# The tail of a sixteen-layer scan kernel with tokens on partitions, and its token lists made during the shared expert

**Profiler page.** How to read it: one execution, slowest core, us unless ns; L and a number is a source line. 1 busy time by engine, 2 the same in 40 slices (tenths; PEclk the granted TensorE clock), 3 DMA queues, 4 the chain that set the end, 5 groups by cost and what they waited for, 6 DMA issues and landing times. The chain is left out here.

```text
span 13472.1 us, 200925 instructions
## 1 busy us (share of the span) xinstructions
PE 12055.9 (89%) x53560; PEld 6552.2 (49%) x53560; DVE 12559.0 (93%) x7301; ACT 11225.6 (83%) x23472; POOL 12295.6 (91%) x3794
## 2 busy tenths in 40 slices
PE   7888899898989888988988888888898998898899
PEld 5444444444444444444444444444444444444776
DVE  4999999999999999999999999999999999999543
ACT  4988888898888989898998989898988989898311
POOL 3999999999999999999999999999999999999033
PEclk8999999999999999999999999999999999999889
DMA  4555555555555555555555555555555555555122
GB/s 131 161 168 160 167 162 162 167 166 168 163 167 160 165 161 162 166 162 167 163 173 161 169 162 159 166 162 166 161 166 162 165 164 168 165 166 164 43 61 69
DMA packets 794048, 2095.45 MB, mean 156 GB/s; under 512 B 97637, under 2 KB 382501, under 8 KB 791841
## 3 DMA queue, kind: packets, MB, share of 16 engines
q1 hardware_dynamic: 697360, 1689.33, 36.1%
q0 software_dynamic: 95808, 403.86, 15.3%
q10 hardware_dynamic: 720, 0.55, 0.0%
HBM read 1419.42 MB, written 288.73 MB: 127 GB/s over the span
## 5 line engine op out<-in xcount | busy, mean ns | idle before, releaser
L986 POOL TENSOR_TENSOR dbu<-dtu_rep,b_rep 128x1944 f32<-128x1944 f32 x2055 | 9328.6, 4778 | 72.3 <-DMA dtu_rep<-dtu_rows 72.3
L924 DVE TENSOR_TENSOR_SCAN h<-ps,dbu 128x972 f32<-128x972 f32 x4105 | 8668.5, 2160 | 174.9 <-POOL dbu L986 125.1
L702 ACT ACTIVATE ps<-dt_rep,A_cur 128x323 f32<-128x323 f32 x12315 | 5874.4, 520 | 825.9 <-DVE h L924 775.3
L519 PE MATMUL ps<-h,fold 128*32 128x486 f32 x16408 | 3785.8, 582 | 357.9 <-DVE h L932 246.3
L932 DVE TENSOR_TENSOR h<-h,ps 128x1944 f32<-128x1944 f32 (+1 forms) x1795 | 3336.3, 1870 | 52.3 <-PE ps L506 25.6
L995 POOL TENSOR_TENSOR h<-h,c_rep 128x972 f32<-128x972 f32 (+1 forms) x769 | 2712.4, 3527 | 1.7 <-DVE h L924 1.2
L519 PEld LDWEIGHTS ps<-h,fold 128*32 128x32 f32 x16408 | 783.7, 110 | 2331.6 <-issue 1628.9
L603 PE MATMUL ps<-u_raw,w_cv 128*128 128x162 f32 (+7 forms) x8256 | 1800.8, 371 | 2.6 <-ACT terms L746 1.3
L603 PEld LDWEIGHTS ps<-u_raw,w_cv 128*128 128x128 f32 x8256 | 1358.5, 190 | 547.5 <-issue 206.2
L552 PE MATMUL ps<-x_norm,w_z 96*128 96x324 f32 (+1 forms) x4128 | 1053.8, 401 | 279.9 <-ACT x_norm L792 238.0
L590 PE MATMUL ps<-x_norm,w_u 96*128 96x324 f32 (+1 forms) x4144 | 994.7, 383 | 232.0 <-ACT x_R L733 228.3
(11 more groups left out here) (189 smaller groups left out, 11801.6 us busy)
## 6 DMA issues: line engine op xcount, KB each, us to landing
dt_rep<-dt_rows SPq DMA_DIRECT2D x1028, 486.0 KB, 5.2
dtu_rep<-dtu_rows SPq DMA_DIRECT2D x1028, 486.0 KB, 5.2
sums<-terms POOLq DMA_DIRECT2D x258, 972.0 KB, 6.7
b_rep<-b_rows SPq DMA_DIRECT2D x1030, 162.0 KB, 3.5
sums<-sums POOLq DMA_DIRECT2D x258, 486.0 KB, 4.7
dt_rows<-sums SPq DMA_DIRECT2D x258, 486.0 KB, 2.9
dtu_rows<-terms SPq DMA_DIRECT2D x258, 486.0 KB, 3.2
c_rep<-b_rows SPq DMA_DIRECT2D x771, 162.0 KB, 5.5
```

Source lines behind the costliest of these rows:

```text
L519: mm = pe.matmul(y_ps[32 * r:32 * r + 32, half, :], fold[:, :], flat(h, step)[:, half * YW:(half + 1) * YW], start=(s < NR), stop=(s == la ...
L702: ins = act.activation(decay[s % 2][:, it * L + 1:(it + 1) * L], dt_rep[:, s % NR, it, 1:L], ACT.Exp, scale=A_cur[:, it * N + s:it * N + s ...
L924: dve.tensor_tensor_scan(flat(h, s), decay[s % 2], flat(dbu, s), 0.0, ALU.mult, ALU.add).then_inc(s_scan, 1)
L986: pool.tensor_tensor(steps(dbu, s, 2), steps(dtu_rep, r, 2), each(b_rep[:, q, :], 2), ALU.mult).then_inc(s_dbu, 1)
```

**Timings so far.**

- median of 3: 13458.04 us
- lowest, highest: 13453.06, 13474.92 us
- the profiled execution: 13473.85 us, span 13472.1 us
- busy over the span: PE, PEld, DVE, ACT, POOL: 89%, 49%, 93%, 83%, 91%
- stages of the tail, from the span's start: scores 12432 to 12583, shared 12583 to 12777.5, place 12777.5 to 12859, experts from 12859

**Reference program.**

```python
h = tok(x, W, b)                      # patches of 16 images times W: 196 tokens each
h = concatenate([h, txt], axis=1)     # (16, 324, 192): 5184 tokens of 192 channels
h = h + attn(layernorm(h))            # 16 Mamba layers, then rmsnorm(out, final_norm_w)
h = h + ffn(layernorm(h))
def ffn(hidden_states, gate_weight, Wg, Wu, Wd, Ws_g, Ws_u, Ws_d):
    x = hidden_states.reshape(n, d)
    scores = sigmoid(x @ gate_weight.T)
    topk_score, topk_ids = top_k(scores.T, capacity)          # 16 experts, 648 tokens each
    xg = x[topk_ids]
    out = einsum('ecf,edf->ecd', silu(xg @ Wg.T) * (xg @ Wu.T), Wd) * topk_score[..., None]
    y = zeros((n, d)).at[topk_ids.reshape(-1)].add(out.reshape(-1, d))
    return y + silu(hidden_states @ Ws_g.T) * (hidden_states @ Ws_u.T) @ Ws_d.T
```

**Modification.** The head stores `h_rows` with tokens on partitions, from copies that VectorE makes of the turned tile. In the tail the residual add goes to GpSimd, the norm's mean and variance are taken along the free axis on VectorE, and `n_rows` is stored in the scores stage. The shared stage drops the matmuls with `two` and the turning back of `nrm`; it runs two bit trials per step for 15 steps, and VectorE adds the stream when it evicts. From step 30 on one expert's list is made per step: VectorE makes the wide factor `at_lo`, GpSimd the narrow one `put`, TensorE multiplies them. The first two experts' weights are loaded and their rows gathered in this stage too. `place_tokens` is gone, and there are two buffers of each factor where there were three.

```diff
+                def store(b):
+                    sp.wait_ge(s_kept, b + 1)
+                    sp.dma_start(h_rows[:, b * ROW:(b + 1) * ROW], h_tok[b % 2][:, :, :].rearrange("p c d -> p (c d)")
+                                 ).then_inc(s_st[b % 2], 16)
...
+                def keep_rows(b):
+                    wait(dve, s_st[b % 2], 16 * (b // 2))
+                    dve.tensor_copy(h_tok[b % 2][:, 0:2, :].rearrange("p c d -> p (c d)"), turned[:, 2 * (b % 2), 0:2 * H])
+                    dve.tensor_copy(h_tok[b % 2][:, 2, :], turned[:, 2 * (b % 2) + 1, 0:H]).then_inc(s_kept, 1)
...
                     if b < B:
                         measure(b)
+                        keep_rows(b)
...
-NH = 3
+NH = 2
...
+                def store(b):
+                    sp.wait_ge(s_nrm, b + 1)
+                    rows = n_rows[b * L:(b + 1) * L, :].rearrange("(s p) d -> p s d", p=TS)
+                    sp.dma_start(rows[:, :, 0:H], n_tok[b % GS][:, :, :]).then_inc(s_st[b % GS], 16)
+                    sp.dma_start(rows[:, :, H:256], n_tok[b % GS][:, :, 128:H]).then_inc(s_st[b % GS], 16)
...
+                def turn(b):
+                    pe.wait_ge(s_nrm, b + 1)
+                    wait(pe, s_ev, 2 * (b - 1))
...
-                for g in range(N_G + 1):
-                    b, p = GS * g, GS * (g - 1)
-                    for i in range(GS):
-                        if g > 0:
-                            gate(p + i)
-                        if g < N_G:
-                            flip(b + i)
-                    if g < N_G:
-                        for i in range(GS):
-                            sum_stream(b + i)
-                        for i in range(GS):
-                            sum_squares_n(b + i)
+                for b in range(B):
+                    turn(b)
+                    if b % GS > 0:
+                        gate(b - 1)
+                    if b % GS == GS - 1:
+                        gate(b)
...
+            @block.gpsimd
+            def _(pool):
+                for b in range(B):
+                    pool.wait_ge(s_scaled, b + 1)
+                    pool.wait_ge(s_h[b % RES], 16 * (b // RES + 1))
+                    pool.tensor_tensor(row(b), row(b), res[b % RES][:, :], ALU.add).then_inc(s_stream, 1)
...
+                squares(0)
+                for k in range(N_G + 3):
                     act.preload_act_table_set(LOG_SET)
-                    if last:
-                        for i in range(GS):
-                            log_n(GS * (g - 1) + i)
-                    if now:
-                        for i in range(GS):
-                            log_x(GS * g + i)
+                    if k < N_G:
+                        log_x(k)
+                    if 2 <= k < N_G + 2:
+                        log_n(k - 2)
                     act.preload_act_table_set(MAIN_SET)
-                    if last:
-                        for i in range(GS):
-                            root_n(GS * (g - 1) + i)
-                    if now:
-                        for i in range(GS):
-                            root_x(GS * g + i)
-                        for i in range(GS):
-                            scale_x(GS * g + i)
-                    for i in range(GS):
-                        if last:
-                            exp_gate(GS * (g - 1) + i)
-                    for i in range(GS):
-                        if now:
-                            square_n(GS * g + i)
-                act.mul(keep["two"][:, :], ident[0:HC, 0:HC], 2.0)
+                    if k < N_G:
+                        root_x(k)
+                    if 2 <= k < N_G + 2:
+                        root_n(k - 2)
+                    if k + 1 < N_G:
+                        squares(k + 1)
+                    if 2 <= k < N_G + 2:
+                        for b in range(GS * (k - 2), GS * (k - 1)):
+                            evict(b)
+                            if b > GS * (k - 2):
+                                exp_gate(b - 1)
+                        exp_gate(GS * (k - 1) - 1)
...
+                def scale(b):
+                    dve.wait_ge(s_rsx, b // GS + 1)
+                    for c in range(TPL):
+                        at = b * TPL + c
+                        ins = dve.scalar_tensor_tensor(out=piece(b, c), in0=piece(b, c), scalar=rs_x[:, at:at + 1],
+                                                       in1=fw[:, :], op0=ALU.mult, op1=ALU.mult)
+                    ins.then_inc(s_scaled, 1)
+
+                def measure(b):
+                    dve.wait_ge(s_stream, b + 1)
+                    wait(dve, s_mom, b - 1)
+                    for c in range(TPL):
+                        ins = dve.bn_stats(stats[b % 2][:, c, :], piece(b, c))
+                    ins.then_inc(s_stat, 1)
+                    dve.wait_ge(s_stat, b + 1)
+                    for c in range(TPL):
+                        ins = dve.bn_aggr(moments[:, b * TPL + c, :], stats[b % 2][:, c, :])
+                    ins.then_inc(s_mom, 1)
...
                 def normalise(b):
-                    dve.wait_ge(s_rsn, b + 1)
-                    dve.tensor_tensor(nrm[:, :, tokens(b)], nrm[:, :, tokens(b)],
-                                      rs_n[b % GS][:, :].unsqueeze(1).broadcast_to([HC, 2, L]), ALU.mult).then_inc(s_nrm, 1)
+                    dve.wait_ge(s_rsn, b // GS + 1)
+                    wait(dve, s_turn, 2 * (b - GS) + 2)
+                    wait(dve, s_st[b % GS], 32 * (b // GS))
+                    for c in range(TPL):
+                        at = b * TPL + c
+                        ins = dve.tensor_scalar(n_tok[b % GS][:, c, :], piece(b, c), moments[:, at, 0:1], rs_n[:, at:at + 1],
+                                                ALU.subtract, ALU.mult)
+                    ins.then_inc(s_nrm, 1)
...
+                for k in range(N_G + 2):
+                    if k < N_G:
+                        for b in range(GS * k, GS * (k + 1)):
+                            scale(b)
+                            if b > GS * k:
+                                measure(b - 1)
+                        measure(GS * (k + 1) - 1)
+                    if 1 <= k <= N_G:
+                        for b in range(GS * (k - 1), GS * k):
+                            normalise(b)
+                    if k > 1:
+                        sigmoid(k - 2)
...
+        HALF = ITER // 2
+        FIRST = HALF + 15
+        FREE = 2 * (3 * FE + EF * H) // ROW - 1
+        p_lists = ps[0:TS, 7, 0:E_N * SL * 5]
...
-                    wait(pe, s_cp, 2 * (k - 1))
-                    for c in range(2):
-                        pe.matmul(p_down[k % 2][:, c * HC:(c + 1) * HC], x_T[:, c, at:at + TS], two[:, :],
-                                  start=(c == 0), stop=False)
+                    wait(pe, s_cp, k - 1)
                     for it in range(SF):
-                        pe.matmul(p_down[k % 2], av[b % 2][:, it, s * TS:(s + 1) * TS], w_d[:, it, :],
-                                  start=False, stop=(it == SF - 1))
-                    for c in range(2):
-                        mm = pe.transpose(p_n[k % 2][:, c * HC:(c + 1) * HC], nrm[:, c, at:at + TS], ident[0:HC, 0:HC])
+                        mm = pe.matmul(p_down[k % 2], av[b % 2][:, it, s * TS:(s + 1) * TS], w_d[:, it, :],
+                                       start=(it == 0), stop=(it == SF - 1))
                     mm.then_inc(s_dn, 1)
...
+                def place(e):
+                    if e == 0:
+                        pe.wait_ge(s_tc, 2)
+                    pe.wait_ge(s_lo, e + 1)
+                    pe.wait_ge(s_put, e + 1)
+                    for j in range(TPC * CH):
+                        mm = pe.matmul(p_lists[:, e * 5 * SL:(e + 1) * 5 * SL], at_lo[e % NH][:, j // 2, :, j % 2],
+                                       put[e % NH][:, j // 2, :, :, j % 2].rearrange("p h v -> p (h v)"),
+                                       start=(j == 0), stop=(j == TPC * CH - 1))
+                    mm.then_inc(s_use, 1)
 
                 for k in range(STEPS + 3):
                     if k < STEPS:
                         gate_up(k)
+                    if k < HALF:
+                        count_above(2 * k)
                     chore(k)
                     if k >= 3:
                         down(k - 3)
+                    if k < HALF:
+                        count_above(2 * k + 1)
+                    if 0 <= k - FIRST - 1 < E_N:
+                        place(k - FIRST - 1)
...
+                def evict(k):
+                    b, s = k // 3, k % 3
+                    dve.wait_ge(s_dn, k + 1)
+                    if s == 0:
+                        wait(dve, s_ost[b % 2], 16 * (b // 2))
+                    at = b * ROW + s * H
+                    dve.scalar_tensor_tensor(out=o_tok[b % 2][:, s, :], in0=p_down[k % 2], scalar=0.5, in1=x_R[:, at:at + H],
+                                             op0=ALU.mult, op1=ALU.add).then_inc(s_cp, 1)
...
+                def spread(e):
```

(110 more changed lines are left out.)

296 lines of the change are left out of this document (95 added, 201 removed).

**Estimate beforehand.** Layers untouched; waits between engines set the scores, VectorE's chain the trials, GpSimd's narrow factors the lists. Scores -41, shared and lists -2, head +9 sum to -34: 13424 us, range 13385 to 13470, 0.57 faster by over 0.2%.

**Effect.** The kernel needs nearly the same time, 0.41% less.

| | before | after |
|---|---|---|
| median | 13461.62 us (5 runs, 13453.06 to 13478.30) | 13404.28 us (5 runs, 13401.50 to 13425.69) |
| ratio | | 0.9959, 95% interval 0.9946 to 0.9973 |
| the profiled execution's span | 13472.1 us | 13423.7 us |

The kernel is 0.41% faster. The medians are 57.3 us apart, the two profiled spans 48.4 us: the profiled execution of after was the slowest of its five. Stretches of the profiled execution of after, with the columns of the earlier trace rows: head, scores, the fifteen steps with two trials, the fifteen that follow, the steps with lists, from the lists to the experts' first transpose, the experts.

The account below looks back on a forecast made before the run.

Parts of the forecast that it names:

- Scores, point by point: Scores stage: no engine full, waits between them set it; seven rounds of 3 to 20 us, 110 us in all, 41 less.
- the sums, the scaling and the flips: Scores stage: sums by ones, ScalarE's scaling and flips go; two vector passes, a GpSimd add, two table loads come in.
- groups that overlap over three rounds: Scores stage: groups now overlap over three rounds, counted within the estimate of 110 us, 41 less.
- Trials and steps in between: Shared stage: fifteen two-trial steps at 5.2 us, bound by VectorE's chain, 78 us; fifteen more at 3.4, 51 us.
- the mis-sized term: Steps with lists: GpSimd's narrow product near 1.4 us, five 7 us, with stretching 8.5 us per expert, 136 us.
- GpSimd set the pace: Steps with lists: narrow factors on GpSimd set the pace, 8.5 us per expert beside VectorE's 2.85 us factor.
- The strongest way to the slow side: Steps with lists: GpSimd products cost 2 us or more, stand still; 72 us more, 13496 us; chance of slower 0.10.
- The merge: Trials to experts: 284 us against 194.5 + 81.5 + 10 for shared stage, place stage and experts' start, 2 less.
- From the lists to the experts: Between lists and experts: the last list, twelve gathers and the barrier add 19 us.
- Head: Head: copies lengthen VectorE's work between turns TensorE waits for, and the store follows them; 9 us more.

**Why the prediction was right, and where a term of it was not.**

The prediction was 13424 us, 34 us less than before, faster. The kernel went from 13461.62 to 13404.28 us (ratio 0.9959, interval 0.9946 to 0.9973), 57.3 us less, 23 more than forecast. The terms below are compared with the two profiled executions, which are 48.4 us apart; the 9 us between the two figures can't be placed in a stage.

**Main cause.** The stage that computes the router's scores went from 141.3 to 99.9 us, 41.4 less. From the first bit trial to the experts it is 19.5 us less (285.3 to 265.8), mainly by making the token lists beside the shared expert, as with the lists back in a stage of their own it took 279.5; the head, the layers and the experts took 12.5 us more together. The scores stage is shorter because, with tokens on partitions, the second norm's mean and variance no longer need TensorE's multiplications by a matrix of ones (10.8 us in each of four rounds), which lay between each round's gates and the logarithm with which ScalarE begins the norm's reciprocal root. With as many such multiplications put back into the new kernel, read by nobody but waited for, the stage took 136.1 us, 36.2 more. With ScalarE's scaling put back instead it took 109.9, and with the second norm of a group one round behind the first, as before, 100.0. These costs overlap, so they need not add up; the sums are by far the largest.

**Scores, point by point.** The prediction had 110 us and 41 less; measured were 99.9 and 41.4 less. It counted the stage of before from 12432 us, while its first work is at 12442.6; so the difference was right and the two lengths 10 us too long each. It named the sums, the scaling and the flips as what goes, and that is right. It also counted on groups that overlap over three rounds; that was wrong, as one round of overlap did as well. Its 110 us were an estimate of seven rounds of 3 to 20 us, so that the difference came out within 0.4 us is partly luck.

**Trials and steps in between.** Predicted 78 us for the fifteen steps with two trials, 5.2 each and bound by VectorE, and 51 for the next fifteen; measured 84.0 and 50.0. A step took 7.0 us while the granted clock was 0.50 (1.2 GHz), with TensorE busy in 5.36 and VectorE in 3.12 of it, and 4.4 at 1.00 (2.4 GHz), with VectorE busy in 3.95. So VectorE nearly fills the step only at the higher clock, and the mean depends on when the clock rises: the same code took 74.4 to 78.8 us in five other kernels, at mean clocks of 0.84 to 0.77, against 0.70 here. The 6 us over the forecast are thus within what this code does by itself. The scores stage now leaves TensorE busy in 53.8 of 99.9 us, at a clock of 0.50 throughout (mean 0.64 before). With useless multiplications there the trials took 71.8 us, only 2.5 below the shortest of the others, so a price of the idle scores stage is not shown.

**Steps with lists: the mis-sized term.** For each expert GpSimd makes the narrow one of the two factors in five products. The prediction took 1.4 us for such a product from rows of 972 and 1944 float elements, 8.5 us per expert with some stretching, 136 us in all. Measured were 113.1 us, 7.1 per expert. A product takes 0.68 us in the median, half of the extrapolation, which was a straight line through two larger sizes of another type; whether size or type makes the difference no run shows. Some stand still, up to 3.36 us, beside VectorE's wide factor of 2.85 us, so that five take 5.9 us. The Trainium skill, "SBUF — State Buffer", section "Who interferes with whom", says that a VectorE instruction with two inputs in SBUF contends with a GpSimd instruction that reads SBUF, and it calls the ports that the two share an exclusive lock. By that rule, the trace agrees: a product takes 677 ns in the median and 3357 at most. Four of 0.68 us with one of about 3.2 (an estimate from the sum) make the 5.9 us of an expert.

But the prediction also had GpSimd set the pace, and it does not. TensorE is busy in 110.3 of the 113.1 us, GpSimd in 92.3. With the five products back on VectorE these steps took 113.7 us, with TensorE busy in 111.6 at a mean clock of 0.85. With the products on GpSimd the same steps took 106.3 us at 0.94, 109.7 at 0.91 and 113.1 at 0.88: the length goes with TensorE's clock. TensorE's own work, shared expert and lists, sets it. What the move of the narrow factor to GpSimd is worth lies between 0.6 and 7.4 us by these figures, 2.4 and 9.2 counted from the end of the trials, and is not separated from the clock. The strongest way to the slow side, small products of 2 us or more that stand still, had its second half right: single products stood still, but the mean was 1.2 us and TensorE waited 2.2 us for them in all.

**The merge.** From the trials to the experts the prediction had 2 us less, measured were 19.5 less (285.3 to 265.8), and 31.5 to 35.2 less in three kernels with the same code in this stretch. This is where the prediction fell short, mainly by the 23 us of the steps with lists. With the lists in a stage of their own (both factors made by VectorE there, the first gathers at the start of the experts), what follows the trials took 204.9 us against 181.8: hiding them is worth 23.1 us, and up to 29.9 against other kernels that make them beside the shared expert. In their own stage the lists take 78.8 us, with TensorE busy in 74.5 at a clock of 0.50 and VectorE in 73.4; among the shared expert's multiplications the same 768 run at a mean of 0.88, in 42.4 us instead of 74.5. The prediction did not count this clock. Part of it is given back later: the experts take 606.9 us against 600.9, 4.4 of them behind the last scatter, and these went away when the first two experts' gathers were issued at the start of the experts. The prediction had nothing for this return.

**From the lists to the experts.** Predicted 19 us, measured 18.7, before 10.9. The prediction named the twelve gathers and the barrier, and the timeline bears it out: GpSimd issues them until 12814.1 us, 11 us behind the shared expert's last eviction, and the experts start at 12816.8. With the gathers put behind the barrier the stretch still took 18.3 us, because the experts then waited 9.4 us for the first rows to land.

**Head.** Predicted 9 us more, measured 6.8; six other kernels with the same head had 5.3 to 9.9 more. Copies and the later store were not tested apart.

**What to carry to other kernels.**

Here the reductions over the partition axis were multiplications on TensorE, 10.8 us a round, and the next function on ScalarE waited for them in every round: look for a layout in which such a reduction runs along the free axis. Work that is moved beside other work should be priced by what it adds to the engine that paces the stretch, so look first for the engine that is full there (110.3 of 113.1 us here). When effects are below 0.3% of the time, read stages between the same events of two traces; untouched code here moved by 21 us. And where the granted clock differs, compare several traces of the same code in that stage before a difference is given to the change: the trials took 74.4 to 84.0 us with unchanged code in them and the same 0.50 ahead of them.

**What the hardware showed that was not expected.**

- TensorE was busy in 74.5 of the 78.8 us of the lists' own stage, with 768 multiplications for the lists alone, and the granted clock was 0.50 throughout. The same multiplications, made between those of the shared expert, ran at a mean of 0.88, and of 0.91 to 0.94 in four other kernels.
- 164 useless multiplications of 128 columns in the scores stage made TensorE busy in 88.7 of 94.6 us and raised the mean clock to 0.75 only.
- One narrow GpSimd product of 0.68 us took up to 3.36 us beside a VectorE instruction of 2.85 us, and the VectorE instruction grew too, from 2849 to 2980 ns in the mean.
- With gathers issued by GpSimd in the block ahead of the experts, the program ended 8.9 us behind the end of the last scatter (five kernels), without them 4.5 or 4.6 us (three kernels). The reason stays open.
